# First attention's probability sums split between GpSimd and VectorE

## The chip, the cores and the metric

The kernel runs on one core of a Trainium2 chip. The metric is device time in microseconds of that core, from the program's start to its end; lower is better. A core has a matrix engine (TensorE, PE in the rows, with its weight loads as PEld), a vector engine (VectorE, DVE), an activation engine (ScalarE, ACT), a general engine (GpSimd, POOL) and a queue engine (SyncE, SP). Each has its own in-order instruction stream. They meet only at semaphores.

## The reference

Two blocks follow each other over x of 64 sequences of 64 tokens of width 128 (4096 tokens). The first is cross attention with 16 heads of 64 and one shared key and value head, with a gated feed-forward beside it. The second is self attention with 16 heads of 8, then a mixture of 8 experts, one per token. The part that matters here is the softmax of the first attention.

```python
q = (xn @ Wq).reshape(b, n, HEADS, DIM_HEAD).transpose(0, 2, 1, 3) * scale
sim = jnp.einsum('bhid,bjd->bhij', q, k)
attn = jax.nn.softmax(sim, axis=-1)          # 64 context tokens a row
out = jnp.einsum('bhij,bjd->bhid', attn, v)
out = out.transpose(0, 2, 1, 3).reshape(b, n, INNER) @ Wo
ff = xn @ Wff1
h, gate = (ff[..., :FF_INNER], ff[..., FF_INNER:])
out = out + jax.nn.silu(gate) * h @ Wff2
```

## The kernel before, in words

**Tiling.** The 4096 rows are worked in 8 groups (`groups`) of 512 rows, each of 4 tiles (`TILES`) of 128 rows, which are two sequences. A list `plan` has one `Step` a group and two more. A step does the first attention of group g (`attn1`) beside the second attention of group g - 1 (`attn2`), and prepares and routes others (`prepare`, `route`). Group 0 has no second attention and group 1 no routing. After the plan comes a loop over 39 expert blocks.

**Order.** No scheduler is at work. Each engine's stream is written out by hand in a function `body(s)`, and an engine runs it in exactly that order. An instruction waits on semaphores by value, and everything behind it on its engine waits too. The matrix products write into four PSUM banks `shared0` to `shared3` in rotation (`psum_uses`), so a product may have to wait until another engine has read the bank's last content (`bank_free`).

**One tile of the first attention,** in program terms:
- TensorE, `scores1`: 64 small products into `score1`, 16 heads of 64 scores a row.
- VectorE, `scores1_in` (L875, L876): the maximum over each head's 64 scores, then scores less maximum into `prob1_even` or `prob1_odd` (the latter a part of the buffer `stage`, and named so in the rows).
- ScalarE, `exp1` (L685): the exponential in place.
- VectorE, `sums1` (L882, L883): the sum of the 64 probabilities of each head and its reciprocal `inv1`.
- GpSimd, `normalise` (L535): probabilities times `inv1`, in place, 128x1024.
- TensorE, `turn_probs` (L1158): eight transposes. ScalarE copies them out (L646), `values1` multiplies them with the values, ScalarE copies the result (L652).

**What stands around it.** On VectorE the loop over tiles p has, in this order: `scores1_in(p + 1)`, `gate_times(p)` (L920, the gate of the feed-forward), `scores2_in(p)` (L870, L871, the second attention's maximum and difference), `sums1(p + 1)`, `out2(p - 1)` (L912, L913, the second attention's output over its sum, which frees a bank). On GpSimd it has: `gated(p)` (L542, which waits for L920), `spread(p + 1)` (L528, the second attention's keys), `scatter(p)` (L546, an indirect DMA of routed rows), `normalise(p + 1)` (L535). `sums1(0)` and `normalise(0)` stand ahead of the loop. TensorE has per tile the scores of the next tile, two feed-forward projections (`fg`, `fh`), the turned probabilities and values of both attentions.

The buffer `stage` is 2 x 2048 elements a partition. In the plan its first half holds the spread keys in elements 0 to 1023, and elements 1024 to 2047 are unused. The second half holds `prob1_odd` and small buffers of the second attention.

Of the kernel before, what the change touches and what calls it, by code (L numbers as in the profile page):

```python
# [21 lines left out]
SEQ = 64  # L22
PER_TILE = P // SEQ
TILES = 4
GT = TILES * P
GB = GT // SEQ
HEADS = 16
# [93 lines left out]
def wait(engine, semaphore, value):  # L121

    if isinstance(value, int) and value <= 0:
        return
    engine.wait_ge(semaphore, value)


def build(nc, x, ctx_in, wq1, wk1, wv1, wo1, wff1, wff2, wq2, wk2, wv2, wo2, vectors, bv, bo, gate_w,
# [11 lines left out]
    with es:  # L140
        def sb(name, shape, dt=F32):
            return es.enter_context(nc.sbuf_tensor(name, shape, dt))
# [4 lines left out]
        def sem(name):  # L147
            return es.enter_context(nc.semaphore(name))
# [68 lines left out]
        stage = sb("stage", [P, 2, 2 * HEADS * SEQ])  # L217
# [8 lines left out]
        max2 = sb("max2", [P, 2, HEADS])  # L226
        sum1 = sb("sum1", [P, HEADS])
        inv1 = sb("inv1", [P, 2, HEADS])
        inv2 = stage[:, 1, GT:GT + 2 * P].rearrange("p (a t) -> p a t", a=2)
        rows_out = sb("rows_out", [P, TILES, ROW])  # L230
        logits = sb("logits", [P, TILES, EXPERTS])
# [80 lines left out]
        score1_free = sem("score1_free")  # L312
        exp1_done = sem("exp1_done")
        inv1_ready = sem("inv1_ready")
        prob1_ready = sem("prob1_ready")
        score2_full = sem("score2_full")
        score2_free = sem("score2_free")
# [48 lines left out]
        def wait_read(engine, s, name):  # L366

            engine.wait_ge(bank_free[s.bank(name)], s.full(name))
# [5 lines left out]
        def buffers(s, which, p):  # L374

            if which == "1":
                return score1, (prob1_even, prob1_odd)[p % 2]
            if s.attn1 or p % 2 == 0:
                return score2, prob2
            return score1, prob1_even  # L380
# [95 lines left out]
        def _(pool):  # L476
# [7 lines left out]
            def inverse_root(which, n, ready, count, done):  # L484
                pool.wait_ge(ready, count)
                nc.gpsimd.tensor_tensor(rstd[which][:, 0:n], var[which][:, 0:n], minus_half[:, 0:n],  # L486
                                        ALU.pow).then_inc(done, 1)
# [38 lines left out]
            def spread(s, p):  # L526

                nc.gpsimd.tensor_tensor(  # L528
                    kspread[:, p % 2], k2X[:, :, None, p, :].to_broadcast([P, 2, QH, SEQ]),
                    own_head[:, None, :, None].to_broadcast([P, 2, QH, SEQ]), ALU.mult).then_inc(spread_ready, 1)  # L530

            def normalise(s, p):
                prob = buffers(s, "1", p)[1]
                pool.wait_ge(inv1_ready, s.item1(p) + 1)
                nc.gpsimd.tensor_tensor(prob[:], prob[:], inv1[:, p % 2, :, None].to_broadcast([P, HEADS, SEQ]),  # L535
                                        ALU.mult).then_inc(prob1_ready, 1)

            def gated(s, p):

                wait_read(pool, s, f"fg{p}")  # L540
                wait_read(pool, s, f"fh{p}")
                nc.gpsimd.tensor_tensor(ffT[:, p, :], ffT[:, p, :], tanh_g[:], ALU.mult).then_inc(gated_ready, 1)  # L542

            def scatter(s, t):

                nc.gpsimd.indirect_dma_start(  # L546
                    out=sorted_in, out_offset=bass.IndirectOffsetOnAxis(ap=position_i[:, t:t + 1], axis=0),
                    in_=rows_out[:, t, :], in_offset=None).then_inc(scattered, 16)

            def z_rows(s):  # L550

                pool.wait_ge(rstd_ready, 2 * s.g - 1)
                for t in range(TILES):
                    nc.gpsimd.tensor_scalar(z[:, t, :], x1[:, t, :], mv["rows"][:, t, 0:1],
                                            rstd["rows"][:, TILES + t:TILES + t + 1], ALU.subtract,
                                            ALU.mult).then_inc(z_step, 1)
                pool.wait_ge(z_step, TILES * s.g)
                wait_read(pool, plan[0], "B")
                nc.gpsimd.tensor_tensor(z[:], z[:], bo_s[:, None, :].to_broadcast([P, TILES, P]),
                                        ALU.add).then_inc(z_ready, 1)  # L560

            def body(s):
                if not (s.attn1 or s.attn2):
                    pool.wait_ge(positions_ready, groups)
                    pool.wait_ge(rest_sum, groups)
                    for t in range(TILES):
                        scatter(s, t)
                    return
                if s.attn2:
                    inverse_root("rows", 2 * TILES, var_ready, 2 * s.g - 1, rstd_ready)  # L570
                    z_rows(s)
                    pool.wait_ge(attn2_consts, 2)
                    wait_read(pool, s, "k2")
                    spread(s, 0)
                else:
                    inverse_root("next", 2 * TILES, next_var_ready, 2, next_rstd_ready)
                    pool.wait_ge(weights_in, WEIGHTS_IN)
                    nc.gpsimd.tensor_copy(bv_wide[:], bv_s[:].to_broadcast([P, P])).then_inc(bv_ready, 1)
                if s.attn1:
                    normalise(s, 0)  # L580
                for p in range(TILES):
                    if s.attn1:
                        gated(s, p)
                    if s.attn2 and p + 1 < TILES:
                        if p:
                            pool.wait_ge(score2_full, s.item2(p - 1) + 1)
                        spread(s, p + 1)
                    if s.route:
                        if p == 0:
                            pool.wait_ge(positions_ready, s.g - 1)  # L590
                            pool.wait_ge(rest_sum, s.g - 1)
                        scatter(s, p)
                    if s.attn1 and p + 1 < TILES:
                        normalise(s, p + 1)
                if s.attn1 and s.g + 2 < groups:
                    inverse_root("next", 2 * TILES, next_var_ready, s.g + 3, next_rstd_ready)
                if s.attn2:
                    inverse_root("rows", TILES, var_ready, 2 * s.g, rstd_ready)
                    wait_read(pool, s, "P")
                    wait(pool, scattered, 16 * TILES * (s.g - 1))  # L600
                    nc.gpsimd.tensor_tensor(rows_out[:, :, RT:RT + P], x1[:], z[:], ALU.add).then_inc(rest_sum, 1)

            for s in plan:
                body(s)
# [211 lines left out]
        def _(dve):  # L816
            count = [0]

            def step(ins):

                count[0] += 1
                ins.then_inc(dve_done, 1)
                dve.wait_ge(dve_done, count[0])
# [57 lines left out]
            def invert_sum(prob, sm, inv, ready):  # L881
                step(nc.vector.reduce_sum(sm[:], prob[:], AX_X))  # L882
                nc.vector.reciprocal(inv, sm[:]).then_inc(ready, 1)  # L883
# [68 lines left out]
                less_max1(score, max1[:, p % 2], prob, score1_free)  # L952

            def sums1(s, p):
                dve.wait_ge(exp1_done, s.item1(p) + 1)
                invert_sum(buffers(s, "1", p)[1], sum1, inv1[:, p % 2], inv1_ready)

            def scores2_in(s, p):
                dve.wait_ge(score2_full, s.item2(p) + 1)
# [3 lines left out]
            def body(s):  # L963
# [37 lines left out]
                if s.attn1:  # L1001
                    scores1_in(s, 0)
                    sums1(s, 0)
                for p in range(TILES):
                    if s.attn1:
                        if p + 1 < TILES:
                            scores1_in(s, p + 1)
                        gate_times(s, p)
                    if s.attn2:
                        scores2_in(s, p)  # L1010
                    if s.attn1 and p + 1 < TILES:
                        sums1(s, p + 1)
                    if s.attn1 and s.attn2 and p:
                        out2(s, p - 1)
                    if s.attn2 and not s.attn1 and p > 1:
                        out2(s, p - 2)
# [406 lines left out]
```

## Time and profile before

| | before |
|---|---|
| median of 3 runs | 682.9 us (682.8 to 683.52) |
| profiled execution | 682.25 us |
| its span, first to last instruction | 680.4 us |
| granted TensorE clock, mean share of full | 0.953 |
| TensorE busy | 557.8 us, 82% |
| VectorE busy | 434.2 us, 64% |
| ScalarE busy | 389.3 us, 57% |
| GpSimd busy | 311.2 us, 46% |

The busy shares are means over the whole span. The eight groups fill the time up to about 530 us, the last second attention and the routing go on to about 590, and the expert blocks take the rest. The middle groups follow each other every 64.5 us or so, and their rows repeat almost to a tenth of a microsecond. A row of the timeline gives the start, the duration and the instruction, and in brackets the idle time of the engine just ahead of it with what ended it. "stage" as an output of L535, L876 or L882's input is `prob1_odd`; "prob" is the second attention's.

### The profile page before, as it was taken

How to read it: one execution, taken by the hardware profiler on the slowest of the kernel's cores; microseconds unless marked ns; L12 is line 12 of the kernel's file. 1: busy time of each engine (PE TensorE's matmuls, PEld its weight loads, DVE VectorE, ACT ScalarE, POOL GpSimd, SP SyncE). 2: the span in 40 equal slices, each digit the busy share in tenths (PEclk: the TensorE clock that was granted, in tenths of full speed). 3: DMA queues.
4: the chain of work that ended last, by engine and by line, in shares of the span. 5: the costliest groups of instructions: out<-in, count | busy, mean ns of one | idle time of the engine just before them, and what ended most of it. 6: DMA issues, size and time to landing. Idle time of an engine off the chain costs nothing. (4 is left out here: it accounts for less than half of the span.)

```text
span 680.4 us, 18564 instructions
## 1 busy us (share of the span) xinstructions
PE 557.8 (82%) x7401; PEld 433.3 (64%) x7401; DVE 434.2 (64%) x1104; ACT 389.3 (57%) x656; POOL 311.2 (46%) x312
## 2 busy tenths in 40 slices
PE   0738998998899899989998998899899564099994
PEld 0535765676676667766775676677567353099994
DVE  4056378558855975597389648845884374367773
ACT  2438278537935783688278627944772341178882
POOL 5025065236624652474257317614661531257774
PEclk9859999999999999999999999999999787589998
DMA  8740000000000000000000000130000000533330
GB/s 191 198 172 1 1 2 2 2 1 10 18 10 2 10 24 2 3 17 16 2 3 17 18 1 8 30 138 1 10 20 7 0 32 2 109 88 102 99 98 27
DMA packets 20650, 25.43 MB, mean 37 GB/s; under 512 B 5711, under 2 KB 15956, under 8 KB 20576
## 3 DMA queue, kind: packets, MB, share of 16 engines
q1 hardware_dynamic: 17216, 17.52, 9.5%
q0 software_dynamic: 2784, 6.32, 2.7%
q8 instruction: 56, 0.92, 0.6%
q10 hardware_dynamic: 576, 0.53, 0.4%
q14 instruction: 18, 0.15, 0.1%
HBM read 16.86 MB, written 7.95 MB: 36 GB/s over the span
## 5 line engine op out<-in xcount | busy, mean ns | idle before, releaser
L486 POOL TENSOR_TENSOR rstd_rows<-var_rows,minus_half 128x8 f32<-128x8 f32 (+1 forms) x16 | 21.3, 1332 | 146.8 <-DVE var_rows L837 76.4
L646 ACT COPY pT<-shared 128x512 f32<-128x512 f32 x128 | 67.8, 586 | 0.0
L1108 PE MATMUL score<-oT,wo_s 64*128 64x256 f32 x512 | 59.3, 382 | 3.0 <-ACT oT L652 3.0
L542 POOL TENSOR_TENSOR ffT<-ffT,tanh_g 128x512 f32<-128x512 f32 x32 | 40.7, 1272 | 42.6 <-DVE tanh_g L920 40.6
L1108 PEld LDWEIGHTS score<-oT,wo_s 64*128 64x128 f32 x512 | 50.1, 187 | 9.8 <-issue 3.4
L652 ACT COPY oT<-shared 128x512 f32<-128x512 f32 x64 | 34.3, 588 | 35.1 <-PE shared L1108 34.9
L870 DVE TENSOR_REDUCE max<-score 128x16 f32<-128x1024 f32 x32 | 39.1, 1221 | 22.9 <-PE score L1108 22.9
L1108 PE MATMUL score<-k1T,qT 64*64 64x64 f32 x2048 | 38.6, 224 | 12.2 <-DVE prob_even L876 11.3
L736 ACT COPY qT<-shared 128x512 f32<-128x512 f32 x64 | 37.5, 586 | 17.3 <-PE shared L1108 12.0
L486 POOL TENSOR_TENSOR rstd_next<-var_next,minus_half 128x8 f32<-128x8 f32 x8 | 13.3, 1665 | 73.9 <-DVE var_next L842 73.9
L1108 PEld LDWEIGHTS score<-k1T,qT 64*64 64x64 f32 x2048 | 33.9, 137 | 17.2 <-issue 16.7
L912 DVE RECIPROCAL stage<-shared 128x128 f32<-128x128 f32 x32 | 29.6, 927 | 23.8 <-PE shared L1108 23.8
L690 ACT ACTIVATE prob<-prob 128x1024 f32<-128x1024 f32 x30 | 31.6, 1054 | 22.5 <-DVE prob L871 22.5
L875 DVE TENSOR_REDUCE max<-score 128x16 f32<-128x1024 f32 x32 | 38.2, 1192 | 9.7 <-PE score L1108 9.6
L619 POOL DMA_INDIRECT out_x<-qT,token_i x39 | 38.9, 997 | 11.3 <-issue 11.3
L777 ACT COPY yT<-score 128x512 f32<-128x512 f32 x8 | 4.7, 586 | 68.0 <-PE score L1108 68.0
L1158 PE MATMUL shared<-ident,prob 128*128 128x128 f32 x240 | 32.4, 279 | 12.6 <-ACT pT L646 8.5
L535 POOL TENSOR_TENSOR prob_even<-prob_even,inv 128x1024 f32<-128x1024 f32 x16 | 30.4, 1900 | 25.5 <-DVE inv L883 25.5
L546 POOL DMA_INDIRECT sorted_in<-rows_out,position_i x32 | 32.9, 1029 | 15.5 <-DVE position_i L946 9.9
L1108 PE MATMUL shared<-pT,v 64*64 64x512 f32 x256 | 35.0, 614 | 5.4 <-DVE tanh_g L920 5.4
L1158 PEld LDWEIGHTS shared<-ident,prob 128*128 128x128 f32 x240 | 27.4, 143 | 18.5 <-ACT prob L690 16.3
L528 POOL TENSOR_TENSOR stage<-k2X,own_head 128x512 f32<-128x512 f32 x32 | 33.2, 1038 | 10.5 <-ACT k2X L700 9.7
(190 smaller groups left out, 1520.7 us busy)
## 6 DMA issues: line engine op xcount, KB each, us to landing
qT<-sorted_in SPq DMA_DIRECT2D x39, 128.5 KB
expert_all<-in_experts SPq DMA_DIRECT2D x2, 2312.0 KB, 9.7
wo_s<-in_wo SPq DMA_DIRECT2D x2, 512.0 KB, 8.3
sorted_in<-filling SPq DMA_DIRECT2D x5, 128.5 KB, 6.1
out_x<-qT,token_i POOLq DMA_INDIRECT x39
sorted_in<-filling ACTq DMA_DIRECT2D x4, 128.5 KB, 5.5
stage<-in_wq SPq DMA_DIRECT2D x1, 512.0 KB, 3.8
stage<-in_wff SPq DMA_DIRECT2D x1, 512.0 KB, 4.8
```

Of the source, the lines that this page charges most:

```text
L486: nc.gpsimd.tensor_tensor(rstd[which][:, 0:n], var[which][:, 0:n], minus_half[:, 0:n], ALU.pow).then_inc(done, 1)
L528: nc.gpsimd.tensor_tensor(kspread[:, p % 2], k2X[:, :, None, p, :].to_broadcast([P, 2, QH, SEQ]), own_head[:, None, :, None].to_broadcast( ...
L542: nc.gpsimd.tensor_tensor(ffT[:, p, :], ffT[:, p, :], tanh_g[:], ALU.mult).then_inc(gated_ready, 1)
L546: nc.gpsimd.indirect_dma_start(out=sorted_in, out_offset=bass.IndirectOffsetOnAxis(ap=position_i[:, t:t + 1], axis=0), in_=rows_out[:, t, ...
L619: nc.gpsimd.indirect_dma_start(out=out, out_offset=bass.IndirectOffsetOnAxis(ap=token_i[:, slot, a:a + 1], axis=0), in_=y_rows[slot][:, a, ...
L646: free(s, name, nc.scalar.copy(to[:, half * HP // 2:(half + 1) * HP // 2, :], take(s, name)[:].rearrange("p (h t) -> p h t", h=HP // 2)))
L652: free(s, f"o1{'ab'[c]}{p}", nc.scalar.copy(oT[:, c, :, p * SEQ:(p + 1) * SEQ], bank[:].rearrange("p (h i) -> p h i", h=HP)))
L736: free(s, f"Q{h}", nc.scalar.copy(qT[:, h, :], take(s, f"Q{h}")[:]))
L870: step(nc.vector.reduce_max(mx, score[:], AX_X))
L875: step(nc.vector.reduce_max(mx, score[:], AX_X))
L1108: return nc.tensor.matmul(to, lhsT, rhs, start=start, stop=stop)
L1158: last = nc.tensor.transpose(bank[:, h * P:(h + 1) * P], prob[:, at:at + 2, :], ident[:])
```

## The change

GpSimd gets a new step `add_halves`: of each head's 64 probabilities it adds the last 32 to the first 32, into a buffer `halves` (128 x 16 x 32) that lies in the unused part of `stage`. VectorE's sum reads `halves`, 512 elements a partition instead of 1024, and waits for `halves_ready` instead of `exp1_done`. The new step stands ahead of `normalise(0)`, and in the loop behind `spread(p + 1)` and ahead of `scatter(p)`. All 32 tiles of the first attention have it.

```diff
+        halves = stage[:, 0, 4 * GT // 2:4 * GT // 2 + GT].rearrange("p (h j) -> p h j", h=HEADS)
...
+            def add_halves(s, p):
+
+                prob = buffers(s, "1", p)[1]
+                pool.wait_ge(exp1_done, s.item1(p) + 1)
+                nc.gpsimd.tensor_tensor(halves[:], prob[:, :, 0:SEQ // 2], prob[:, :, SEQ // 2:], ALU.add).then_inc(
+                    halves_ready, 1)
...
                 if s.attn1:
+                    add_halves(s, 0)
                     normalise(s, 0)
...
                         spread(s, p + 1)
+                    if s.attn1 and p + 1 < TILES:
+                        add_halves(s, p + 1)
                     if s.route:
...
             def sums1(s, p):
-                dve.wait_ge(exp1_done, s.item1(p) + 1)
-                invert_sum(buffers(s, "1", p)[1], sum1, inv1[:, p % 2], inv1_ready)
+                dve.wait_ge(halves_ready, s.item1(p) + 1)
+                invert_sum(halves, sum1, inv1[:, p % 2], inv1_ready)
```

GpSimd's stream in the loop of a middle group, before, from the gated product of tile 0 on:

```order
L542 TENSOR_TENSOR ffT<-ffT,tanh_g 128x512
L528 TENSOR_TENSOR stage<-k2X,own_head 128x512
L546 DMA sorted_in<-rows_out,position_i 33920x257
L535 TENSOR_TENSOR stage<-stage,inv 128x1024
L542 TENSOR_TENSOR ffT<-ffT,tanh_g 128x512
```

The same place of the changed kernel, where these lines are 2 to 9 higher (L551 is the gated product, L530 the spread keys, L538 the new add, L555 the scatter, L544 the normalisation):

```order
L551 TENSOR_TENSOR ffT<-ffT,tanh_g 128x512
L530 TENSOR_TENSOR stage<-k2X,own_head 128x512
L538 TENSOR_TENSOR stage<-stage 128x512
L555 DMA sorted_in<-rows_out,position_i 33920x257
L544 TENSOR_TENSOR stage<-stage,inv 128x1024
L551 TENSOR_TENSOR ffT<-ffT,tanh_g 128x512
```

The add of tile 1 has come in behind the spread keys; the scatter and the normalisation each stand one place further back. On VectorE the order of the instructions is the same, and what the sum waits for is another. Here is the changed kernel from the gate product of tile 0 to the sum of tile 1, with the semaphores:

```order
L932 SCALAR_TENSOR_TENSOR tanh_g<-tanh_g,shared 128x512 [waits tanh_done]
L882 TENSOR_REDUCE max<-score 128x16 [waits score2_full]
L883 TENSOR_TENSOR prob<-score,max 128x1024 [waits dve_done]
L894 TENSOR_REDUCE sum<-stage 128x16 [waits halves_ready]
L895 RECIPROCAL inv<-sum 128x16 [waits dve_done]
```

The sum (L882 before, L894 here) now stands behind a wait for GpSimd; nothing else has moved on this engine.

## Rows read from the trace of the kernel before

**Rows 1.** timeline of TensorE, group 4; start us, us, instruction, [idle before <-releaser].
```profile
291.06 1.09 PE L1158 MATMUL shared<-ident,prob_even 128*128 128x128 f32 x8 [0.52 <-POOL prob_even L535]
...
298.95 1.09 PE L1108 MATMUL shared<-pT,v 64*64 64x512 f32 x8 [0.76 <-DVE tanh_g L920]
...
301.43 1.09 PE L1158 MATMUL shared<-ident,stage 128*128 128x128 f32 x8
...
312.28 0.51 PE L1108 MATMUL shared<-xnT_hi,wff_hi 128*128 128x512 f32 x1 [1.15 <-DVE stage L913]
```

**Rows 2.** the same view of VectorE, group 4.
```profile
287.52 1.22 DVE L882 TENSOR_REDUCE sum<-prob_even 128x16 f32<-128x1024 f32 x1 [1.12 <-ACT prob_even L685]
...
288.95 1.16 DVE L875 TENSOR_REDUCE max<-score 128x16 f32<-128x1024 f32 x1
...
291.28 0.68 DVE L920 SCALAR_TENSOR_TENSOR tanh_g<-tanh_g,shared 128x512 f32<-128x512 f32 x1
...
294.27 1.21 DVE L882 TENSOR_REDUCE sum<-stage 128x16 f32<-128x1024 f32 x1
...
295.68 1.16 DVE L875 TENSOR_REDUCE max<-score 128x16 f32<-128x1024 f32 x1
...
303.68 1.22 DVE L875 TENSOR_REDUCE max<-score 128x16 f32<-128x1024 f32 x1
...
306.07 0.68 DVE L920 SCALAR_TENSOR_TENSOR tanh_g<-tanh_g,shared 128x512 f32<-128x512 f32 x1
307.19 1.22 DVE L870 TENSOR_REDUCE max<-score 128x16 f32<-128x1024 f32 x1 [0.44 <-PE score L1108]
...
311.00 0.89 DVE L912 RECIPROCAL stage<-shared 128x128 f32<-128x128 f32 x1
```

**Rows 3.** the same view of GpSimd, group 4.
```profile
292.04 1.27 POOL L542 TENSOR_TENSOR ffT<-ffT,tanh_g 128x512 f32<-128x512 f32 x1 [1.03 <-DVE tanh_g L920]
293.27 1.04 POOL L528 TENSOR_TENSOR stage<-k2X,own_head 128x512 f32<-128x512 f32 x1
294.48 1.10 POOL L546 DMA_INDIRECT sorted_in<-rows_out,position_i  x1 [0.17 <-issue]
295.86 1.90 POOL L535 TENSOR_TENSOR stage<-stage,inv 128x1024 f32<-128x1024 f32 x1 [0.28 <-DVE inv L883]
```

**Rows 4.** the same view of ScalarE, group 4.
```profile
286.43 1.06 ACT L685 ACTIVATE prob_even<-prob_even 128x1024 f32<-128x1024 f32 x1 [0.69 <-DVE prob_even L876]
```

**Rows 5.** groups by shape: names, shapes, count, busy us, mean ns, idle before.
```profile
L542 POOL TENSOR_TENSOR ffT<-ffT,tanh_g 128x512 f32<-128x512 f32 x32 | 40.7, 1272 | 42.6 <-DVE tanh_g L920 40.6 <-ACT ffT L680 2.1
...
L1049 DVE TENSOR_REDUCE padded<-ffT 128x8 f32<-128x312 f32 x1 | 0.5, 478 | 0.0
```

**Rows 6.** VectorE's timeline, tile 3's scores in groups 1 and 5.
```profile
110.97 1.23 DVE L875 TENSOR_REDUCE max<-score 128x16 f32<-128x1024 f32 x1 [1.13 <-PE score L1108]
...
368.31 1.23 DVE L875 TENSOR_REDUCE max<-score 128x16 f32<-128x1024 f32 x1 [0.44 <-PE score L1108]
```

**Rows 7.** VectorE's timeline, group 0.
```profile
54.87 0.68 DVE L920 SCALAR_TENSOR_TENSOR tanh_g<-tanh_g,shared 128x512 f32<-128x512 f32 x1
...
57.92 1.23 DVE L875 TENSOR_REDUCE max<-score 128x16 f32<-128x1024 f32 x1 [0.33 <-PE score L1108]
...
60.33 0.68 DVE L920 SCALAR_TENSOR_TENSOR tanh_g<-tanh_g,shared 128x512 f32<-128x512 f32 x1
...
62.78 0.25 DVE L883 RECIPROCAL inv<-sum 128x16 f32<-128x16 f32 x1
```

**Rows 8.** TensorE's timeline, group 0.
```profile
65.07 1.09 PE L1158 MATMUL shared<-ident,stage 128*128 128x128 f32 x8 [0.36 <-POOL stage L535]
```

**Rows 9.** stretches: length, busy (count) of PE PEld DVE ACT POOL, PEclk, DMA.
```profile
308.00:312.00 4.00, 2.98 (x63) 2.17 (x59) 3.90 (x6) 4.00 (x9) 2.93 (x4) 1.00 0.11 37
...
546.00:550.00 4.00, 1.23 (x6) 1.23 (x7) 3.93 (x4) 1.06 (x1) 3.34 (x5) 0.80 0.09 33
```

**Rows 10.** TensorE's timeline, last group.
```profile
548.77 1.97 PE L1158 MATMUL shared<-ident,prob 128*128 128x128 f32 x8 [2.87 <-ACT prob L690]
```

More of the change, by code:

```diff
@@ L314, in build @@
         inv1_ready = sem("inv1_ready")
+        halves_ready = sem("halves_ready")
         prob1_ready = sem("prob1_ready")
```

## The prediction

> **What bounds the kernel now.** I read the timelines of TensorE, VectorE, GpSimd and ScalarE over one middle group first, then the groups by shape. The groups 2 to 6 repeat almost to 0.1 us, so one of them, the attention stretch from 284 to 320 us (group 4), stands for the rest. I count groups from 0 and call the four 128-row tiles of a group p = 0 to 3.
>
> TensorE carries the most work (the table ahead), but in this stretch it stops, and the rows say for whom: 0.52 us for GpSimd's normalised probabilities, 0.76 us for VectorE's gate product, 1.15 us for VectorE's L913, which frees the bank of the second half of the feed-forward projection of tile 3 [rows 1]. VectorE meanwhile runs without a gap. From L882 of tile 0 at 287.52, itself started as soon as the exponential was there, each instruction follows the last up to 307.19, where the first wait is one of 0.44 us [rows 2, 4]. So in this stretch VectorE sets the pace, with TensorE close behind it: a delay of VectorE arrives at the 1.15 us stop in full. A gain on VectorE would count as well, and this is what the change has to be read against. Outside the stretch VectorE waits for TensorE, and a shift is passed on as it is.
>
> GpSimd stands idle for part of the stretch, but not where it matters. After VectorE's gate product L920 (of tile p) it does the product L542, then the spread keys L528, then a scatter L546, and then waits for the inverses [rows 3].
>
> **The change part by part.** *VectorE's sum gets shorter.* L882 takes 1.21 us for 1024 elements a partition; another sum over the last axis, L1049, takes 0.478 us for 312 [rows 5]. The line through both gives 1.03 ns an element, so 512 elements take 0.69 us: 0.52 us saved, 32 times, 16.6 us of busy time. From the start of L882 to the next VectorE work behind the reciprocal it is 1.41 us now (294.27 to 295.68), so 0.89 us then [rows 2].
>
> *GpSimd gets 32 adds of 128x512 with two full inputs.* The nearest row is L542, two full inputs of 512 elements: 1.27 us. L528, also 512 out but with a repeated input operand, takes 1.04 us. The normalisation L535 of 1024 elements takes 1.90 us [rows 3, 5]. So the add lies between 1.04 and 1.90 us; that its rows are 32 elements long inside rows of 64 could only lengthen it. I take 1.27. The normalise product and the scatter keep their sizes.
>
> The Trainium skill (GPSIMD Engine Reference, "Performance versus the Vector engine") puts a two-input elementwise operation on GpSimd at about 2.6 cycles of 1.2 GHz an element, bound by one read port. For 512 elements that is an estimate of 1.1 us; L542's 1.27 us agrees with it once a start cost is allowed. With 1.1 us the sum below would be some 5 us smaller. The same section says that elementwise work belongs on VectorE at about half the time, which speaks against this change.
>
> *The wait.* VectorE's sum no longer waits for the exponential but for the add, and on GpSimd the add of tile p+1 stands behind the gated product of tile p and the spread keys of tile p+1. The gated product in turn waits for VectorE's L920. So from each L920 the order is fixed:
> - L920 runs 0.68 us, hand-over 0.08 us (291.96 to 292.04) [rows 2, 3];
> - L542 to the next start 1.23 us (292.04 to 293.27), L528 1.04 us, the add 1.27 us, hand-over 0.04 us;
> - the sum, the reciprocal and the start of the next work 0.89 us.
>
> That is 5.23 us from the start of L920 to VectorE's next work, where it is 4.40 us now (291.28 to 295.68) [rows 2]. Now VectorE does L870 and L871 in that time and reaches the sum at 2.99 us; then it would reach it at the same moment and stand for 1.35 us until 4.34. The wait of 1.35 us less the 0.52 saved is **+0.83 us**. Behind the waiting sum stand the reciprocal, the out2 pair L912 and L913, and the next scores' maximum; TensorE waits for each.
>
> *The four places of a group.*
> - Tile 0: the exponential ends at 287.49 [rows 4]. Now VectorE's next work starts at 288.95, 1.46 us on. Then: 0.08 + 1.27 + 0.04 + 0.89 = 2.28 us. +0.82.
> - Tile 1, behind the L920 at 291.28: +0.83. Tile 2 has the same chain: +0.83.
> - Tile 3: L920 starts at 306.07, L870 waits 0.44 us for TensorE, and L912 starts at 311.00: 4.93 us [rows 2]. Then 5.23. +0.30. TensorE reaches its scores 1.65 us later by then, VectorE 2.48, so that 0.44 us wait is used up.
>
> Sum 2.78 us at L913, for which TensorE already stops [rows 1]. What hides a part: the scores of tile 3 must be waited for by VectorE before L875. In group 4 there is no such wait (303.68) [rows 2], and none in the same row of groups 2, 3, 6 and 7. In group 5 it is 0.44 us, in group 1 1.13 us [rows 6]. Group 5 then gives 2.34. In group 1 the scores come 0.82 + 0.83 = 1.65 us later themselves, as TensorE's values wait for the L920 of tile 1 (the 0.76 us stop), so 1.65 + 0.30 = 1.95.
>
> Group 0 has no second attention. There is no L870, L871 or L528 between: VectorE reaches the sum early and so waits longer. From L920 to the next work: 0.68 + 0.08 + 1.23 + 1.27 + 0.04 + 0.89 = 4.19 us, where it is 3.05 now (54.87 to 57.92), +1.14 twice. In the last tile the inverse ends 2.70 us after the start of L920 (60.33 to 63.03) and would at 4.19 less the 0.17 us to the next start plus the reciprocal's 0.25, 4.27: +1.57 [rows 7]. TensorE stops there for the normalised tile already [rows 8]. With tile 0's 0.82: 4.67 us.
>
> The scatters: each is issued behind the add instead of ahead of it. It takes 1.1 us with its issue, while VectorE sums for 0.89, so the normalisation starts 0.1 to 0.3 us later than the inverses allow. TensorE turns tile 1 at 301.43, 3.7 us after its normalisation ends at 297.76 [rows 1, 3], since the values of tile 0 stand ahead of it. So this costs nothing here; without that cover it would be up to 0.3 us a tile.
>
> **The sum.** Five groups at 2.78 = 13.9, group 5 2.34, group 1 1.95, group 0 4.67: **+22.9 us** (13.9 + 2.34 + 1.95 + 4.67 = 22.86). The profiled execution took 682.25 us (span 680.4 and 1.85 around it); 682.25 + 22.9 = 705.15. The median of the runs is 0.65 above the profiled one, so the forecast lies between 705.1 and 705.8; I say 705.3. The last 150 us (second attention alone, experts) have none of this and only start later.
>
> **Rivals.**
> 1. *The add is cheaper,* as L528: 0.23 us less at up to 32 places, -7.4 us: 698. For it: the repeated operand is the one difference of L528. Against: the add has no such operand, and L542, which has none either, takes 1.272 us on the mean of 32 [rows 5]. 0.08.
> 2. *The add is dearer,* up to L535's 1.90: 0.63 x 32 = +20 us: 725. For it the short rows; against it that L535 does twice the elements. Halfway, 1.5 us, gives 713. 0.09.
> 3. *TensorE is the real pace and takes up the delays of tiles 1 and 2,* so that the 0.82 and 0.30 of tiles 0 and 3 are left: 1.1 us a group, +9, 692 (rounded up for group 0). For it: in group 1 VectorE waits 1.13 us for TensorE. Against: VectorE has no idle between 287.5 and 307.2. 0.08.
> 4. *The clock drops.* TensorE's stops of 0.52, 0.76 and 1.15 us grow to 1.3 (+0.82), 1.6 (+0.83) and 1.5 us (it arrives about 2.4 us later itself, and L913 2.78). Where it stood 2.87 us for the last group's probabilities, the granted clock was 0.80 in the 4 us around and the eight turns took 1.97 us instead of 1.09 [rows 1, 9, 10]. About 0.9 us more a group: +7, 712. Against: the stops so far, 1.15 us among them, leave the clock at 1.00 [rows 9]. 0.07.
> 5. *Not slower:* the add is done when VectorE asks for it, and the shorter sum counts. The place is the sum behind L871: GpSimd would have to have product, keys and add done within 2.31 us of L920's end instead of 3.66. It decides at an add of 0.44 us, where 0.83 is made up; below that up to 0.52 a tile, 16.6 us in all, is gained: 666 to 682. No row of 512 elements on GpSimd comes near 0.44 us. 0.03.
>
> **How the numbers follow.** My forecast has 0.65, with its own range 700 to 710. The range of 8 in 10 takes in the cheap add (698) below and halfway to the dear one and the clock above: 695 to 716. A measurement here tells apart about 0.2%, 1.4 us. Every case but the fifth is beyond that: slower 0.96, within 0.02, faster 0.02.
>
> **What the changed profile would show.** The new add as a group of 32 at about 1.27 us. The sum at 0.69 us, with about 1.35 us of idle ahead of it in tiles 1 and 2, released by the add on GpSimd. In a middle group TensorE's three stops grow as in rival 4, and the group's period grows by 2.8 us; group 0's by 4.7. VectorE's busy time falls by 16.6 us, GpSimd's rises by 41. The forecast is wrong if the add is far from 1.27 us, if the sum doesn't wait for GpSimd, or if the periods grow by less than the delay at L913.

## The result, and the profile after

| | before | after |
|---|---|---|
| median | 682.85 us (680.0 to 683.52, 4 runs) | 706.85 us (704.42 to 707.64, 4 runs) |
| profiled execution | 682.25 us | 707.64 us |
| its span | 680.4 us | 705.8 us |
| granted TensorE clock, mean | 0.953 | 0.945 |
| VectorE busy | 434.2 us | 418.4 us |
| GpSimd busy | 311.2 us | 351.6 us |

The change makes the kernel slower: the ratio of after to before is 1.0354, with a 95% interval of 1.0315 to 1.0393. That is 24.0 us more at the median and 25.4 in the profiled spans. Both parts do what they say. VectorE has 15.8 us less work and GpSimd 40.4 more.

First the groups by shape of the changed kernel. The columns are names and shapes, count, then busy us, mean ns of one, then the engine's idle time ahead of them and what ended it.

```profile
L894 DVE TENSOR_REDUCE sum<-stage 128x16 f32<-128x512 f32 x32 | 21.9, 686 | 51.5 <-POOL stage L538 51.5
...
L538 POOL TENSOR_TENSOR stage<-prob_even 128x512 f32<-128x512 f32 x16 | 20.4, 1276 | 8.6 <-ACT prob_even L697 8.6
L538 POOL TENSOR_TENSOR stage<-stage 128x512 f32<-128x512 f32 x16 | 20.4, 1276 | 0.0
```

L894 is the old L882 and L538 is the new add. The sum costs 0.686 us (L882 at 1.21 in [rows 2]), the add 1.276. VectorE saves 15.8 us of work and now stands 51.5 us ahead of these sums, where the old sums had waited 11.1 us for ScalarE in the whole program. Each of the 32 sums waits, and always for GpSimd.

Next the timeline of VectorE in group 4 of the changed kernel (start us, duration us, instruction, and in brackets the idle time ahead of it with what ended it). L932 is the old L920, L887 the old L875, L924 the old L912.

```profile
297.19 1.22 DVE L888 TENSOR_TENSOR prob_even<-score,max 128x1024 f32<-128x1024 f32 x1
300.91 0.69 DVE L894 TENSOR_REDUCE sum<-stage 128x16 f32<-128x512 f32 x1 [2.49 <-POOL stage L538]
301.63 0.25 DVE L895 RECIPROCAL inv<-sum 128x16 f32<-128x16 f32 x1
301.80 1.16 DVE L887 TENSOR_REDUCE max<-score 128x16 f32<-128x1024 f32 x1
...
304.14 0.68 DVE L932 SCALAR_TENSOR_TENSOR tanh_g<-tanh_g,shared 128x512 f32<-128x512 f32 x1
...
308.43 0.69 DVE L894 TENSOR_REDUCE sum<-stage 128x16 f32<-128x512 f32 x1 [1.22 <-POOL stage L538]
309.15 0.25 DVE L895 RECIPROCAL inv<-sum 128x16 f32<-128x16 f32 x1
309.32 1.16 DVE L887 TENSOR_REDUCE max<-score 128x16 f32<-128x1024 f32 x1
...
317.98 1.21 DVE L887 TENSOR_REDUCE max<-score 128x16 f32<-128x1024 f32 x1
...
320.37 0.68 DVE L932 SCALAR_TENSOR_TENSOR tanh_g<-tanh_g,shared 128x512 f32<-128x512 f32 x1
321.06 1.22 DVE L882 TENSOR_REDUCE max<-score 128x16 f32<-128x1024 f32 x1
...
324.65 0.69 DVE L894 TENSOR_REDUCE sum<-stage 128x16 f32<-128x512 f32 x1 [1.12 <-POOL stage L538]
325.38 0.25 DVE L895 RECIPROCAL inv<-sum 128x16 f32<-128x16 f32 x1
325.55 0.90 DVE L924 RECIPROCAL stage<-shared 128x128 f32<-128x128 f32 x1
```

Read it beside [rows 2]. From L932 at 304.14 to the next work behind the reciprocal at 309.32 it is 5.18 us, where it was 4.40. The stretch that had no gap has one at every sum. The wait of 0.44 us for the second attention's scores beside tile 3 (L870 in [rows 2]) is gone (L882 at 321.06 follows without one).

What VectorE waits for is seen on GpSimd, same group, same columns:

```profile
304.89 1.27 POOL L551 TENSOR_TENSOR ffT<-ffT,tanh_g 128x512 f32<-128x512 f32 x1 [1.03 <-DVE tanh_g L932]
306.12 1.04 POOL L530 TENSOR_TENSOR stage<-k2X,own_head 128x512 f32<-128x512 f32 x1
307.12 1.28 POOL L538 TENSOR_TENSOR stage<-stage 128x512 f32<-128x512 f32 x1
308.56 1.10 POOL L555 DMA_INDIRECT sorted_in<-rows_out,position_i  x1 [0.16 <-issue]
309.69 1.91 POOL L544 TENSOR_TENSOR stage<-stage,inv 128x1024 f32<-128x1024 f32 x1
```

GpSimd's own wait is the same 1.03 us for the gate product as in [rows 3]. From there it works without a gap through product, keys and add, and VectorE's sum starts at 308.43, 0.03 us behind the add's end. The normalisation (L544) does not wait for the inverses here any more; GpSimd is late by itself.

On TensorE, same group, same columns, the three stops of [rows 1] have grown from 0.52, 0.76 and 1.15 us to these:

```profile
303.92 1.09 PE L1170 MATMUL shared<-ident,prob_even 128*128 128x128 f32 x8 [1.36 <-POOL prob_even L544]
...
312.59 1.09 PE L1120 MATMUL shared<-pT,v 64*64 64x512 f32 x8 [1.54 <-DVE tanh_g L932]
314.04 0.65 PE L1120 MATMUL shared<-pT,v2block 128*32 128x64 f32 x32 [0.36 <-ACT pT L658]
...
326.82 0.50 PE L1120 MATMUL shared<-xnT_hi,wff_hi 128*128 128x512 f32 x1 [1.40 <-DVE stage L925]
```

To see where the 25.4 us lie, take the starts of one instruction that every step with a second attention has once (the addition that makes its x rows, L974 before and L986 after). The distance from one to the next is a group's period:

| stretch | before | after | more |
|---|---|---|---|
| program start to the first L986, with group 0's attention | 83.01 | 88.38 | 5.37 |
| group 1 | 64.41 | 65.99 | 1.58 |
| groups 2, 3, 4 | 64.23 each | 66.76, 66.76, 66.77 | 2.53, 2.53, 2.54 |
| group 5 | 64.63 | 66.99 | 2.36 |
| group 6 | 64.30 | 67.77 | 3.47 |
| group 7 | 61.67 | 64.21 | 2.54 |
| the rest | 149.69 | 152.17 | 2.48 |

(Each row starts where the row above it ends; the two profiles' own rounding is 0.02 us.) The middle groups have one figure, 2.53 us. Two stretches stand out, group 0 and group 6, and so does the rest, in which the change has no instruction. The first row also holds the loading of the inputs ahead of group 0. The time from the start to group 0's first maximum, which no edit here touches, is 42.03 us before and 41.21 after, and up to 43.87 in the profiles of the experiments below. So for group 0 itself I give the distance from that first maximum to the turn of its last tile: 23.04 us before, 27.57 after.

### The profile page after: what moved, and what is told of

Read it like the earlier page. It is cut to its first block and busy times, and to the rows that moved or that the text cites. A ratio compares the mean times of both kernels' runs of the same rounds, so it can differ in the third digit from the quotient of the medians.

```text
span 705.8 us, 18596 instructions
## 1 busy us (share of the span) xinstructions
PE 564.5 (80%) x7401; PEld 438.2 (62%) x7401; DVE 418.4 (59%) x1104; ACT 390.3 (55%) x656; POOL 351.6 (50%) x344
## 5 line engine op out<-in xcount | busy, mean ns | idle before, releaser
L551 POOL TENSOR_TENSOR ffT<-ffT,tanh_g 128x512 f32<-128x512 f32 x32 | 40.7, 1273 | 38.1 <-DVE tanh_g L932 32.2
L882 DVE TENSOR_REDUCE max<-score 128x16 f32<-128x1024 f32 x32 | 39.1, 1220 | 23.3 <-PE score L1120 23.2
L894 DVE TENSOR_REDUCE sum<-stage 128x16 f32<-128x512 f32 x32 | 21.9, 686 | 51.5 <-POOL stage L538 51.5
L924 DVE RECIPROCAL stage<-shared 128x128 f32<-128x128 f32 x32 | 29.7, 927 | 26.3 <-PE shared L1120 26.3
L887 DVE TENSOR_REDUCE max<-score 128x16 f32<-128x1024 f32 x32 | 38.0, 1189 | 8.7 <-PE score L1120 8.5
L555 POOL DMA_INDIRECT sorted_in<-rows_out,position_i x32 | 32.9, 1029 | 15.4 <-DVE position_i L958 9.9
L1170 PEld LDWEIGHTS shared<-ident,prob 128*128 128x128 f32 x240 | 27.5, 143 | 17.7 <-ACT prob L702 15.5
L530 POOL TENSOR_TENSOR stage<-k2X,own_head 128x512 f32<-128x512 f32 x32 | 33.2, 1039 | 10.1 <-ACT k2X L712 9.6
```

Source lines behind the costliest of these rows:

```text
L530: nc.gpsimd.tensor_tensor(kspread[:, p % 2], k2X[:, :, None, p, :].to_broadcast([P, 2, QH, SEQ]), own_head[:, None, :, None].to_broadcast( ...
L555: nc.gpsimd.indirect_dma_start(out=sorted_in, out_offset=bass.IndirectOffsetOnAxis(ap=position_i[:, t:t + 1], axis=0), in_=rows_out[:, t, ...
L882: step(nc.vector.reduce_max(mx, score[:], AX_X))
L887: step(nc.vector.reduce_max(mx, score[:], AX_X))
L1170: last = nc.tensor.transpose(bank[:, h * P:(h + 1) * P], prob[:, at:at + 2, :], ident[:])
```

## The experiments

The theory: VectorE's stream is in order, and its sum now waits for an add that stands on GpSimd behind two instructions which have nothing to do with it. So the time is lost by place, not by load. The rivals are that GpSimd is overloaded by the 32 adds, that the shared memory or the ports suffer from them, and that TensorE sets the pace and the rest is its clock. The first four runs shared one set of runs of the kernel before (median 683.21 us), the last three another (684.02).

**The add without the wait.** GpSimd does all that it does in the changed kernel; VectorE sums as before. (`normalise` also waits for `halves_ready`, on its own engine, so that the add's end is still waited for; the diff leaves that line out.)

```diff
 def sums1(s, p):
-    dve.wait_ge(halves_ready, s.item1(p) + 1)
-    invert_sum(halves, sum1, inv1[:, p % 2], inv1_ready)
+    dve.wait_ge(exp1_done, s.item1(p) + 1)
+    invert_sum(buffers(s, "1", p)[1], sum1, inv1[:, p % 2], inv1_ready)
```

> GpSimd does the 32 adds at their place, but VectorE sums all 64 probabilities as in the kernel before and waits for the exponential. The normalisation also waits for the add, which is long done by then. Theory (the cost is VectorE's wait for the add): 683 us, within 3 us of before, since the normalisation comes at most 1 us later and TensorE asks for it 3.7 us after it ends. Rival (the 41 us more of GpSimd work delay the normalisation, the spread keys or the scatter, and that is the cost): 700 to 707 us, as the changed kernel.

Measured: 685.39 us, ratio 1.0022 (0.9994 to 1.0049). The middle groups have periods of 64.24, 64.24 and 64.23 us, those of before to 0.01. So the adds as load are free in the groups with both attentions: 40.9 us of GpSimd's time (16 x 1.279 + 16 x 1.277), with the scatters and normalisations that they push back, cost such a group nothing. Group 0 is the exception. Nothing covers its last normalisation, and TensorE's 0.36 us stop for it [rows 8] becomes 0.92, 0.56 us in all:

```profile
65.88 1.09 PE L1171 MATMUL shared<-ident,stage 128*128 128x128 f32 x8 [0.92 <-POOL stage L545]
```

On this kernel's GpSimd and VectorE (one fence each, both group 4, columns as above):

```profile
294.09 1.04 POOL L530 TENSOR_TENSOR stage<-k2X,own_head 128x512 f32<-128x512 f32 x1
295.09 1.27 POOL L538 TENSOR_TENSOR stage<-stage 128x512 f32<-128x512 f32 x1
```

```profile
295.09 1.21 DVE L895 TENSOR_REDUCE sum<-stage 128x16 f32<-128x1024 f32 x1
296.33 0.25 DVE L896 RECIPROCAL inv<-sum 128x16 f32<-128x16 f32 x1
```

The sum of 1024 starts at 295.09 without a wait, in the same moment as the add. VectorE ends its full sum (296.30) before the add is over (296.36): the case against the change in two rows.

**The short sum without GpSimd.** The kernel before, its sum over half of each row. It leaves the other half out of the sums, so its output is another; only its time counts.

```diff
-    invert_sum(buffers(s, "1", p)[1], sum1, inv1[:, p % 2], inv1_ready)
+    invert_sum(buffers(s, "1", p)[1][:, :, 0:SEQ // 2], sum1, inv1[:, p % 2], inv1_ready)
```

> The kernel before, but VectorE sums only the first 32 of the 64 probabilities of each head and there is no add: the second half is left out of the sums, so the output is another. Theory (VectorE sets the pace of the attention stretch, each 0.52 us it saves or loses arrives at the stop in front of L913): 4 x 0.52 = 2.1 us less in each of the 7 groups with both attentions, 1 to 2 in group 0, about 667 us. Rival (TensorE is the pace): 679 to 683 us.

Measured: 674.18 us, ratio 0.9885 (0.9854 to 0.9916), 9 us faster and 7 short of what I expected. A middle group has 62.92 us, 1.31 less than before, where four sums save 2.1. VectorE's timeline of this kernel, group 4, shows the larger part of what took the rest:

```profile
285.98 0.69 DVE L920 SCALAR_TENSOR_TENSOR tanh_g<-tanh_g,shared 128x512 f32<-128x512 f32 x1 [0.18 <-ACT tanh_g L679]
...
297.85 1.23 DVE L875 TENSOR_REDUCE max<-score 128x16 f32<-128x1024 f32 x1 [0.41 <-PE score L1108]
```

The second row had no wait in [rows 2] (L875 at 303.68). With three sums shortened ahead of it, TensorE's scores are late. The first wait is new too; some 0.2 us lie in gaps too short to be printed. TensorE's stop in front of L913 shrinks from 1.15 to 0.61 us. Group 0 gains 0.8 us (1 to 2 expected). So the stretch is bound by VectorE in one direction only: what delays VectorE arrives in full (the next two runs), and of what speeds it up 1.3 us of 2.1 a group arrive.

**The wait without the short sum.** The changed kernel, with VectorE waiting for the add and then summing the whole row.

```diff
-    invert_sum(halves, sum1, inv1[:, p % 2], inv1_ready)
+    invert_sum(buffers(s, "1", p)[1], sum1, inv1[:, p % 2], inv1_ready)
```

> The changed kernel, but VectorE sums all 64 probabilities again while it still waits for the add: the wait without the saving. Theory: the sum starts 1.35 us later in tiles 0, 1 and 2 and 0.82 in tile 3 of a group; 4.6 us a middle group, 4.2 and 3.5 in groups 5 and 1, 6.8 in group 0: +37 us, 720 us, 14 us above the changed kernel. Rival (the wait is mostly hidden and something else costs the 24 us): 705 to 710 us, as the changed kernel.

Measured: 726.39 us, ratio 1.0639 (1.0613 to 1.0665). Most groups are where they were expected: 68.92 us in the middle ones (+4.69), 67.94 in group 1 (+3.53). Against the changed kernel this is 2.16 us a middle group, four times the 0.53 us between the two sums (1.220 and 0.686). The 6 us beyond the forecast are 1.6 in each of groups 3 and 6 (70.47 and 70.58), 1.7 behind the turn of group 0's last tile, 1.2 ahead of group 0 and 0.5 at the end. The windows of this kernel show group 3's (columns: stretch, length, busy us and count of PE, PEld, DVE, ACT, POOL, then the granted clock):

```profile
272.00:276.00 4.00, 4.00 (x25) 2.04 (x27) 0.99 (x1) 1.26 (x3) 2.27 (x2) 0.63 0.09 33
...
324.00:328.00 4.00, 2.36 (x44) 1.16 (x48) 3.74 (x4) 2.85 (x5) 2.97 (x4) 0.77 0.00 0
328.00:332.00 4.00, 4.00 (x99) 3.29 (x92) 2.94 (x5) 3.69 (x8) 3.38 (x3) 0.80 0.11 37
```

TensorE was granted 0.63 of full speed in the first of them, so most of those 4 us ran at the lower of its two levels, 1.2 GHz. But the other two windows are of group 4, which lost as much clock and has the period that was expected. The difference is where the clock fell. TensorE's rows, first group 3, then group 4:

```profile
255.17 1.09 PE L1120 MATMUL shared<-pT,v 64*64 64x512 f32 x8 [2.08 <-DVE tanh_g L932]
...
270.50 0.50 PE L1120 MATMUL shared<-xnT_hi,wff_hi 128*128 128x512 f32 x1 [1.96 <-DVE stage L925]
...
325.64 1.51 PE L1120 MATMUL shared<-pT,v 64*64 64x512 f32 x8 [2.08 <-DVE tanh_g L932]
```

In group 3 it fell behind the last stop of the stretch, the 1.96 us one. VectorE then stands 3.71 us for TensorE's next scores, 2.13 in group 4, and the group is 1.6 us longer. In group 4 it fell behind the 2.08 us stop of tile 1. TensorE still had waits for VectorE ahead of it there, and those took the loss up: the stops of 0.52 and 0.28 us that group 3 has behind tile 1 are gone in group 4.

**The add twice.** The changed kernel with one more add of the same operands, into another unused part of `stage`, ahead of the real one. (`normalise` also waits for `spare_ready`, on its own engine.)

```diff
+nc.gpsimd.tensor_tensor(spare[:], prob[:, :, 0:SEQ // 2], prob[:, :, SEQ // 2:], ALU.add).then_inc(spare_ready, 1)
 nc.gpsimd.tensor_tensor(halves[:], prob[:, :, 0:SEQ // 2], prob[:, :, SEQ // 2:], ALU.add).then_inc(
     halves_ready, 1)
```

> The changed kernel with the add done twice, the first into a spare buffer, ahead of the real one. Theory (the add stands in full on the chain from L920 to VectorE's next work): 1.27 us more at each of 32 places, 40 us on top of the changed kernel, 745 us, a middle group longer by 5 us more. Rival (it is the hand-over between engines that costs, or TensorE takes up most of it): under 20 us on top, 715 to 725 us.

Measured: 746.46 us, ratio 1.0929 (1.0889 to 1.097). A middle group has 71.71 us, 4.95 more than after. By four places that is 1.24 us for each second add, whose own duration is 1.28 and whose distance to the next start is a little less. VectorE's idle time ahead of the 32 sums goes from 51.5 to 91.9 us, or 1.26 each. Group 0 costs 4.97 us more. At every place the work ahead of the sum is paid in full, and nothing hides any of it. The clock is no part of this. Its mean was 0.916 in this profile (0.945 after) and TensorE was busy 582.2 us instead of 564.5, but its long waits for the add took that up as in group 4 above. Ports and memory are out as well: what they cost would have shown in the run with the adds alone.

**The add one place earlier.** If the place is what costs, the same work in another order should get it back. Here the add goes ahead of the spread keys.

```diff
 gated(s, p)
+add_halves(s, p + 1)
 spread(s, p + 1)
-add_halves(s, p + 1)
```

(Conditions are left out in this diff and the next.)

> The changed kernel with the add of tile p+1 issued between the gated product and the spread keys, no longer behind both. Theory: the sum can start 3.34 us after the start of L920 instead of 4.34. VectorE reaches it at 2.99, so tiles 1 and 2 cost -0.2 us each, tile 3 -0.5, tile 0 stays at +0.8: -0.1 us a group in groups 1 to 7; group 0 has no spread and keeps its +4.5. About 686 us, 20 us below the changed kernel. Rival (the order on GpSimd doesn't matter, its load or the hand-over does): 704 to 707 us.

Measured: 691.45 us, ratio 1.0101 (1.0064 to 1.0138). The same 32 adds, and 15.4 us faster than the changed kernel. A middle group has 64.32 to 64.36 us, 2.4 less than after and 0.1 more than before. VectorE's waits for the add in group 4 of this kernel:

```profile
294.49 0.69 DVE L894 TENSOR_REDUCE sum<-stage 128x16 f32<-128x512 f32 x1 [2.49 <-POOL stage L538]
301.03 0.69 DVE L894 TENSOR_REDUCE sum<-stage 128x16 f32<-128x512 f32 x1 [0.24 <-POOL stage L538]
307.70 0.69 DVE L894 TENSOR_REDUCE sum<-stage 128x16 f32<-128x512 f32 x1 [0.37 <-POOL stage L538]
```

Tile 0 still waits its 2.49 us, since nothing stands between it and the exponential. Tiles 1 and 2 fall from 1.22 to 0.24 and 0.37. Group 0 has no spread keys, gains nothing here and costs 4.5 us, as forecast. The 5 us beyond the forecast are mostly where the edit has no instruction: 3.3 in the last 153 us and 1.1 ahead of group 0; group 5 adds 0.65. The kernel is still slower than before.

**The add ahead of the gate product too.**

```diff
+add_halves(s, p + 1)
 gated(s, p)
 spread(s, p + 1)
-add_halves(s, p + 1)
```

> The changed kernel with the add of tile p+1 issued ahead of the gated product of tile p. Theory: the add is done when VectorE reaches the sum in tiles 1 to 3, so each gives the full -0.52 us, tile 0 keeps +0.8: -0.7 us a group in groups 1 to 7, -5 in all. In group 0 the sum waits for the exponential and then the add, +0.8 a tile, +3. About 681 us, slightly faster than before. Rival (the gated product comes later and holds ScalarE's next tanh): 686 to 695 us.

Measured: 686.08 us, ratio 1.0037 (1.0016 to 1.0059). A middle group has 64.00 us, 0.23 less than before. The sums of tiles 1 to 3 don't wait any more, tile 0 does. I had expected 0.7 less: tile 0 costs 0.8, three short sums save 1.56. In group 4 VectorE has a wait of 0.49 us for tile 3's scores instead, the same cut as with the short sum alone. Group 0 costs 2.4 us (3 expected), and 1.8 us lie ahead of it, where the edit has no instruction. So the forecast of 681 us, slightly faster than before, missed: the kernel is slightly slower. The rival that was named shows in group 0 alone, where ScalarE's tanh waits for the late gated product twice, 1.68 and 0.72 us.

**The same, for tiles 1 to 3 of the groups with a second attention only.** Tile 0 and group 0 do the full sum on VectorE as before. The diff is against the run before this one.

```diff
-    if s.attn1 and p + 1 < TILES:
+    if s.attn1 and s.attn2 and p + 1 < TILES:
         add_halves(s, p + 1)
 ...
-add_halves(s, 0)
 ...
 def sums1(s, p):
+    if p and s.attn2:
+        dve.wait_ge(halves_ready, (TILES - 1) * (s.g - 1) + p)
+        invert_sum(halves, sum1, inv1[:, p % 2], inv1_ready)
+    else:
+        dve.wait_ge(exp1_done, s.item1(p) + 1)
+        invert_sum(buffers(s, "1", p)[1], sum1, inv1[:, p % 2], inv1_ready)
```

> As the one with the add ahead of the gated product, but only in tiles 1 to 3 of groups 1 to 7; tile 0 and all of group 0 sum 64 probabilities on VectorE as before. Theory: three times -0.52 us a group on VectorE with nothing added, 1.5 us x 7 = -11 us, 672 us, 1.6% faster than before; TensorE's stop in front of L913 shrinks from 1.15 to about 0.1 us. Rival (TensorE has become the pace after the first 0.5 us): -3 to -4 us, 679 us.

Measured: 676.66 us, ratio 0.9891 (0.9854 to 0.9928) against the kernel before. This version is faster than both. The theory's 672 us missed by 4.7, though, and the rival's 679 by 2.3. A part of the gain is taken up by TensorE; In the profile 0.9 us more lie ahead of group 0 and 1.7 in the last stretch, where the edit has no instruction. A middle group has 63.17 us: 1.06 less than before and 0.83 less than with tile 0 split as well, which is the +0.82 that the prediction had for tile 0. VectorE of this kernel, group 4:

```profile
289.49 1.23 DVE L882 TENSOR_TENSOR prob<-score,max 128x1024 f32<-128x1024 f32 x1
290.63 0.68 DVE L893 TENSOR_REDUCE sum<-stage 128x16 f32<-128x512 f32 x1
291.34 0.25 DVE L894 RECIPROCAL inv<-sum 128x16 f32<-128x16 f32 x1
...
299.59 1.22 DVE L886 TENSOR_REDUCE max<-score 128x16 f32<-128x1024 f32 x1 [0.49 <-PE score L1123]
...
303.02 1.23 DVE L881 TENSOR_REDUCE max<-score 128x16 f32<-128x1024 f32 x1 [0.35 <-PE score L1123]
```

And GpSimd of this kernel, same group:

```profile
288.89 1.28 POOL L538 TENSOR_TENSOR stage<-stage 128x512 f32<-128x512 f32 x1 [1.53 <-ACT stage L696]
290.13 1.29 POOL L551 TENSOR_TENSOR ffT<-ffT,tanh_g 128x512 f32<-128x512 f32 x1
```

And TensorE's stop for the bank:

```profile
307.57 0.50 PE L1123 MATMUL shared<-xnT_hi,wff_hi 128*128 128x512 f32 x1 [0.54 <-DVE stage L924]
```

The add starts when ScalarE's exponential is there, in time that GpSimd had stood idle, and ends at 290.17. VectorE is at its two second-attention instructions until then and starts the sum at 290.63 without a wait. The gate product starts at 290.13, 1.7 us later than L931 (287.64 and 0.75 on) allows, and none of this group's waits names it. What three short sums save (3 x 0.53 = 1.6 us) arrives as 1.06. The wait of 0.49 us for tile 3's scores is new and takes most of the rest; the one of 0.35 stood at 0.44 before. TensorE's stop for the bank is 0.54 us, where about 0.1 was expected.

## Why the prediction was right, and which terms were off

The forecast was 705.3 us, the median is 706.85, in the range of 695 to 716 and in the forecast's own range of 700 to 710.

*The add at 1.27 us, the sum at 0.69.* Measured 1.276 and 0.686. Rival 1 (an add of 1.04) and rival 2 (up to 1.90) are out by that row alone; the short inner rows of 32 elements cost nothing beside L551's 1.273. The rule quoted there from the Trainium skill (GPSIMD Engine Reference, "Performance versus the Vector engine"), 2.6 cycles an element, gave an estimate of 1.1 us; the measured 1.276 decides, and the row L542 was the better guide. Its statement that elementwise work takes GpSimd about twice the time agrees with these traces as far as two operations that are not quite the same can show it: gate products of 512 elements take 0.68 us on VectorE (L932) and 1.27 on GpSimd (L551).

*The order on GpSimd from L920 to the sum.* Right in each link: the hand-over from L932 to L551 0.75 us with the product itself (0.76 forecast), 1.23 to the keys, then 1.00 to the add instead of 1.04, then 1.31 to the sum and 0.89 to the next work. That is 5.18 us, not 5.23. The wait ahead of the sums of tiles 1 and 2 is 1.22 us instead of 1.35.

*The places of a group.* Tile 0: +0.83 (0.82 forecast). Tiles 1 and 2: +0.78 and +0.79 (+0.83 each). Tile 3: +0.25 (+0.30). Together 2.65, less 0.12 of small gaps that VectorE had between L912 and the maximum of tile 3's scores (302.42 to 303.68 before, 1.26 us; 316.84 to 317.98 after, 1.14): 2.53, where the forecast was 2.78. Three numbers were 0.04 or 0.05 too high for one reason, an instruction behind the spread keys starts 0.04 us earlier than its duration says, and I left out a slack too small to be printed as a wait.

*TensorE's stops,* forecast at 1.3, 1.6 and 1.5 us, are 1.36, 1.54 and 1.40. They grow by 0.84, 0.78 and 0.25, the delays of tiles 0, 1 and 3, so TensorE follows here. Rival 3, in which it takes up tiles 1 and 2 (1.1 us a group), is out: the period grew by 2.53.

*Groups 5 and 1.* Group 5: +2.36 (2.34). Group 1: +1.58 where 1.95 was forecast. The step that failed is that tile 3's scores would come 1.65 us later by TensorE. VectorE's maximum of these scores lies 22.19 us behind that of tile 0 after the change and 20.86 before, so 1.33 later, and its wait of 1.13 us [rows 6] is gone: VectorE itself arrives last, by 0.83 + 0.78 + 0.79 less the 1.13, or 1.27 (0.06 are in small gaps). The measured 1.33 and tile 3's 0.25 give the 1.58.

*Group 0.* From tile 0's difference to tile 3's inverse it takes 24.02 us instead of 19.49, +4.53 (4.67 forecast). VectorE's sums of tiles 1 to 3 wait 2.63 us each there.

*The clock was left out of the sum.* Rival 4 had it, in every group, for 7 us at a chance of 0.07. It fell in two. These are windows of the changed kernel (same columns as the window above), first the turned probabilities and values of group 4 for comparison, then the same place of group 6, then group 0:

```profile
312.24:316.24 4.00, 3.29 (x72) 2.10 (x76) 2.74 (x4) 4.00 (x10) 3.68 (x4) 1.00 0.00 0
446.00:450.00 4.00, 3.31 (x58) 2.10 (x59) 2.75 (x4) 4.00 (x10) 3.69 (x4) 0.73 0.01 4
68.00:72.00 4.00, 3.23 (x16) 3.23 (x17) 0.00 (x0) 1.70 (x3) 1.95 (x2) 0.62 0.00 0
```

And TensorE's timeline there:

```profile
68.78 1.81 PE L1170 MATMUL shared<-ident,stage 128*128 128x128 f32 x8 [1.94 <-POOL stage L544]
...
315.06 1.09 PE L1170 MATMUL shared<-ident,stage 128*128 128x128 f32 x8
...
446.33 1.09 PE L1120 MATMUL shared<-pT,v 64*64 64x512 f32 x8 [1.54 <-DVE tanh_g L932]
447.78 1.05 PE L1120 MATMUL shared<-pT,v2block 128*32 128x64 f32 x32 [0.36 <-ACT pT L658]
449.61 1.88 PE L1170 MATMUL shared<-ident,stage 128*128 128x128 f32 x8
```

In group 0 the stop of 0.36 us [rows 8] becomes 1.94, the clock falls behind it, and the same eight turns take 1.81 us instead of 1.09; with what follows it costs 1.66 us more than the 4.53 (19.60 us from the turn to the first L986, 17.94 before). In group 6 the stops are those of group 4, 1.54 and 0.36 us, but the next 32 products take 1.05 instead of 0.65 and the turns 1.88 instead of 1.09; 0.94 us of that arrive in the period.

*The rest, +2.48 us.* The change has nothing there. Ahead of it TensorE stands 2.87 us in both kernels for the last group's probabilities (548.77 in [rows 10], 571.44 after), but the eight turns behind the next products take 1.10 us in the profiled execution of before (at 552.27) and 1.97 after (at 575.34). The run with the adds alone, whose middle groups have before's periods, has the same slow turns (1.97 us at 553.02) and a rest of 152.35 us. The seven experiments have rests of 149.92 to 153.01 us in no order that the edits would give. So this looks like a difference between executions that fell to the side of after by chance; each kernel has one profiled execution, so that isn't shown. The four runs of after, at mean clocks of 0.945, 0.95, 0.948 and 0.953, took 707.64, 706.38, 707.31 and 704.42 us.

The account of the spans: the chain of waits 4.53 + 1.58 + 2.53 + 2.53 + 2.54 + 2.36 + 2.53 + 2.54 = 21.1 us (22.9 forecast), the clock 1.66 + 0.94 = 2.6 (0 forecast), the rest 2.5 (0), and 0.8 less ahead of group 0's attention: 25.4. So the mechanism and the size of the middle groups are right by reasoning, but that the total is so close is in part luck: terms that were 1.8 too high stood against about 4.3 us that the forecast did not have.

*"A gain on VectorE would count as well"* does not hold as written either, though no term of the sum rests on it. It counts 1.3 us of 2.1 a group (short sum alone) and 1.06 of 1.6 (the last version), since the scores are late for the rest. The rival "not slower" asked for an add of 0.44 us; what makes the change pay is not a faster add but an earlier one.

What stays open: what decides whether the clock falls at a place where the stops are the same as in a group where it doesn't (behind 1.54 and 0.36 us here, behind 2.08 in the run that waits and sums in full). No run here separates that. What a fall costs is clearer: 1.6 us behind the last stop of the stretch, nothing in group 4 of that run, where TensorE still had waits ahead.

## What to carry to other kernels

Before a part of a step is moved to another engine, write down what stands in that engine's stream between the moment the input is ready and the part's place, and add it to the part's own time; compare that with when the first engine would have got to the work by itself. Idle time elsewhere in the engine doesn't enter (46% busy before; adding 41 us of work cost 0.6 us, while waiting for it cost 21). Put the part ahead of work that nobody waits for yet, and don't split it where the two halves can only follow each other, as in the first tile of a group. Price losses and gains apart: a delay on the engine that sets the pace is paid in full, a gain arrives only in part once the next engine's work is late.

## What was not expected of the hardware

TensorE's clock can differ at the same place of two groups with the same stops: full in group 4, 0.73 over 4 us in group 6 of one execution. In the last stretch the same eight turns took 1.10 us in one profile and 1.97 in another. Executions of one kernel differ by up to 7 us (680.87 to 687.74 us for the kernel before, 13 runs); how much of that is the clock isn't shown. A 2.5 us difference outside the changed stretch, in one profile each, says nothing about a change of this size.

A lower clock can also cost nothing. In the run with the add twice TensorE was busy 17.7 us longer than after, and the middle groups still grew by the second adds alone.

An instruction's cost in a chain on GpSimd is the distance to the next start, not its duration. The spread keys take 1.04 us and the next instruction starts 1.00 behind their start; the gate product takes 1.27 and the next starts 1.23 behind. The 0.03 to 0.05 us of overlap come back at each link.
